# Two adapter layers, one dense: sixteen tile sums replaced by seven products of halves

## The chip, the cores and the metric

One Trainium2 chip. The program runs on all 8 NeuronCores, one batch of 512 tokens on each, with nothing passed between them. The metric is the device time of the slowest core in microseconds.

## The reference

Shapes are per core: `x` is 512 tokens by 2048.

```python
x = x + (x @ B0[id0].T) @ A0[id0].T                    # rank 16
x = x + (x @ W.T + bias) + scale[id1] * (x @ a1[id1].T) @ b1[id1].T
```

All in float32. W is 2048 x 2048, the same for every core.

## The kernel before

x lies transposed in SBUF: 16 input chunks of 128 partitions (inputs) by 512 tokens (`x_raw`). Each output tile of 128 outputs by 512 tokens is summed in a PSUM bank over the 16 input chunks. W^T comes in 32 chunks of 512 KB: 4 input chunks by 256 outputs (a pair of tiles).

To keep float32 accuracy with the float32r type of TensorE, each operand is split in a rounded part and a rest: ScalarE casts (`x_hi`, `w_hi`), VectorE subtracts (`x_lo`, `w_lo`), and each product is three matmuls, hi*hi, hi*lo, lo*hi (`three`, L586 to L588). The identity is added to the diagonal blocks of W on VectorE, so that the product holds the "x +" of layer two.

Order of the work. While x lands, TensorE multiplies raw x with the first pair of tiles (`second`, `three`), and z = B0 x is formed beside it (`z_part`, L598 and L599, both layers' small matrices stacked in `down`). The first pair is later mended with a small product G (`gc_part`, L607 and L608: A0 against W and a1, 288 and 256 columns). Then x1 = x + A0 z: sixteen matmuls `correction` (L626), each added to `x_raw` by VectorE (`add_x1`, L448), cast by ScalarE (`round_x1`, L319), split by VectorE (`rest_x1`, L453). z of layer two is z of raw x plus a 16 by 16 cross term (`cross_term`). Pairs 1 to 7 then run over x1 (L586 to L588), each tile closed by a rank matmul (`rank_side`, L592), and ScalarE moves the bank to a stage with the bias (`evacuate`, L325), which SP stores.

Queues: SP issues all loads of x (`load_x`, at most four ahead) and W (`load_w`, each waiting for the split of the chunk three before it) and all stores. GpSimd builds the identity, computes row numbers, gathers the adapter rows (`indirect_dma_start`, L558: B0 and A0, then a1, then `up`, which waits for `x_landed[-3]`), and splits six chunks of W (L573). ScalarE and VectorE follow orders written out by hand: x and W of the head as they land, `round_down`/`rest_down` (L300, L430), `round_A0_a`, `round_up` (L312), `rest_up` (L442, one ahead of z's rest at L494, one behind all corrections), then the x1 loop, then chunks 10 to 31 of W (`round_w` L292, `rest_w` L422; `w_lo` has six slots of 4 input chunks).

Of the kernel before, what the change touches and what calls it, by code (L numbers as in the profile page):

```python
# [4 lines left out]

P = 128
# [13 lines left out]


# [6 lines left out]
W_RAW = 3  # L36
W_SPLIT = 6

X_GROUPS = 10 * [1] + 3 * [2]
X_START = [sum(X_GROUPS[:g]) for g in range(len(X_GROUPS))]  # L40
X_GROUP_OF = [g for g, n in enumerate(X_GROUPS) for _ in range(n)]

FIRST_PIECES = [(0, 1), (1, 2), (2, 4), (4, 6), (6, 8), (8, 10), (10, 12)]
PIECE_OF = [i for i, (k, end) in enumerate(FIRST_PIECES) for _ in range(k, end)]
FIRST_CHUNKS = FIRST_PIECES[-1][1] // KQ

STAGE = 4

SCALE_COLS = 4


# [5 lines left out]

Z_LAG = 8

EARLY = 12  # L60

G_FIRST, G_EACH = 7, 3


GC_AT = 8
CROSS_AT = 8
# [4 lines left out]
def two_adapter_layers(  # L71
# [10 lines left out]
    with ExitStack() as ctx:  # L82
# [49 lines left out]
        cleared = sem("cleared")  # L132
        bias_landed = sem("bias_landed")
# [3 lines left out]
        x_landed = [sem(f"x_landed{g}") for g in range(len(X_GROUPS))]  # L137
        w_first_landed = [sem(f"w_first_landed{i}") for i in range(len(FIRST_PIECES))]
# [25 lines left out]
        g_rounded = sem("g_rounded")  # L164
        g_ready = sem("g_ready")
# [3 lines left out]
        z0_cleared = sem("z0_cleared")  # L169
        second_done = sem("second_done")  # L170
        correction_done = sem("correction_done")
        x1_added = sem("x1_added")
        x1_rounded = sem("x1_rounded")
        x1_ready = sem("x1_ready")
        tile_done = sem("tile_done")
        evacuated = sem("evacuated")
        stored = [sem(f"stored{s}") for s in range(STAGE)]

        def w_pieces(c):

            return len(FIRST_PIECES) + c + 1 - FIRST_CHUNKS

        def raw_piece(i):
            k, end = FIRST_PIECES[i]
            return w_raw[:, k // KQ, k % KQ:(end - 1) % KQ + 1]

        def w_wait(engine, c):

            slot = c % W_RAW
            engine.wait_ge(w_landed[slot], 16 * (c // W_RAW + (slot >= FIRST_CHUNKS)))  # L190

        def diagonal_chunk(c):

            p, q = divmod(c, QUARTERS)
            return q == PAIR * p // KQ

        W_BEFORE_Z = range(QUARTERS, W_SPLIT)
        W_BEHIND_X1 = {3: W_SPLIT, 7: W_SPLIT + 1, 11: W_SPLIT + 2, 14: W_SPLIT + 3}  # L200
        W_SPLIT_BY_X1 = W_SPLIT + len(W_BEHIND_X1)

        def split_by(p):


            return min(QUARTERS * (p + 1) - 1 + W_SPLIT, CHUNKS)
# [3 lines left out]
        @block.sync  # L210
        def _(sp):
            def load_x(g):
                k, n = X_START[g], X_GROUPS[g]
                sp.dma_start(x_raw[:, k:k + n], x_t[:, k:k + n]).then_inc(x_landed[g], 16)  # L214

            def load_first_w(i):
                k, end = FIRST_PIECES[i]
                sp.dma_start(raw_piece(i), w_t[k // KQ, :, k % KQ:(end - 1) % KQ + 1]  # L218
                             ).then_inc(w_first_landed[i], 16)

            def load_w(c):
# [12 lines left out]
            load_first_w(1)
            load_x(2)
            load_first_w(2)
            load_x(3)

            for g in range(4, len(X_GROUPS)):
                sp.wait_ge(x_landed[g - 4], 16)  # L240
                if g == 4:
                    load_first_w(3)
                if g == 6:
                    load_first_w(4)
                if g == 7:
                    load_first_w(5)
                if g == 9:
                    load_first_w(6)
                if g == 11:
                    load_w(3)  # L250
                load_x(g)
            sp.dma_start(bias_sb[:], bias_t).then_inc(bias_landed, 16)

            for c in range(QUARTERS, split_by(1) + W_RAW):
                load_w(c)
            for p in range(1, PAIRS):
                for c in range(split_by(p - 1) + W_RAW if p > 1 else CHUNKS, min(split_by(p) + W_RAW, CHUNKS)):
                    load_w(c)
                for t in range(PAIR * p if p > 1 else 0, PAIR * (p + 1)):
                    store(t)  # L260

            for s in range(STAGE):
                sp.wait_ge(stored[s], 16 * (KC // STAGE))

        @block.scalar
        def _(act):
            def round_x(g):
                k, n = X_START[g], X_GROUPS[g]
                act.wait_ge(x_landed[g], 16)
                nc.scalar.copy(x_hi[:, k:k + n], x_raw[:, k:k + n]).then_inc(x_rounded, 1)  # L270

            def round_first_w(i):
                k, end = FIRST_PIECES[i]
                act.wait_ge(w_first_landed[i], 16)
                if i < PAIR:
                    act.wait_ge(w_diag, i + 1)
                nc.scalar.copy(w_hi[:, k:end, 0:WIDTH], raw_piece(i)).then_inc(w_rounded, 1)  # L277

            def round_w(c):
                slot = c % W_SPLIT * KQ  # L280
                w_wait(act, c)
                if diagonal_chunk(c):
                    act.wait_ge(w_diag, PAIR + c // QUARTERS)

                before = c - W_SPLIT
                if 0 <= before < QUARTERS - 1:
                    act.wait_ge(gc_chunk_done, before + 1)
                elif before == QUARTERS - 1:
                    act.wait_ge(second_done, KC)
                elif before >= QUARTERS:  # L290
                    act.wait_ge(w_used, before - QUARTERS + 1)
                nc.scalar.copy(w_hi[:, slot:slot + KQ, 0:WIDTH], w_raw[:, c % W_RAW]  # L292
                               ).then_inc(w_rounded, 1)

            def round_down():

                for layer, landed, raw in ((0, ba0_landed, ba0_raw[:, 0]), (1, a1_landed, a1_raw[:])):
                    at = slice(layer * HALF, layer * HALF + 3 * RANK)
                    act.wait_ge(landed, 16)
                    nc.scalar.copy(down[:, :, at].rearrange("p k (g r) -> p k g r", r=RANK),  # L300
                                   raw.unsqueeze(2).to_broadcast([P, KC, 3, RANK])
                                   ).then_inc(down_rounded, 1)
# [51 lines left out]
            for c in W_BEFORE_Z:  # L354
                round_w(c)
# [420 lines left out]
```

## Time and profile before

| | |
|---|---|
| median of 3 runs | 224.12 us |
| lowest, highest | 222.58, 224.61 us |
| profiled execution, span of its slowest core (6) | 221.3 us |
| spans of its 8 cores | 217.3 to 221.3 us |
| mean granted clock of core 6 | 0.991 |
| TensorE busy | 206.5 us, 93%, 872 matmuls |
| VectorE busy | 81.7 us, 37% |
| ScalarE busy | 69.8 us, 32% |
| read from HBM, written | 22.43 MB, 4.19 MB |

The profiled execution is one run. Its own time is known by its span, from the first to the last instruction of the slowest core; the times of the runs also hold what lies around the span. Busy times of TensorE are those of overlapping, pipelined matmuls: the pitch from start to start is what a matmul costs. DMA waits appear as idle time of the engine that waits.

### The profile page before, as it was taken

Reading aid. Unit: us, or ns where it says so; the run is one execution under the profiler, and the core shown is the slowest. Engines: PE = TensorE matmul, PEld = TensorE weight load, DVE = VectorE, ACT = ScalarE, POOL = GpSimd, SP = SyncE. Lnnn points to the kernel's source line nnn. Section 1 sums busy time; section 2 is a strip of 40 time slices with the busy share of each in tenths; the row PEclk is TensorE's granted clock in tenths of the full one; section 3 lists DMA queues with packets and bytes.
Section 4 is the critical chain, followed back from the end, with each engine's and each line's share of the span. In section 5 each row is a group of like instructions: output and inputs, shape, how many; then the busy total and the mean of one; then the engine's idle time right before and its main releaser. Section 6 shows DMA issues by size and latency. Waiting matters only on the chain.

```text
span 221.3 us, 2146 instructions; the slowest of 8 cores (217.3 to 221.3 us)
## 1 busy us (share of the span) xinstructions
PE 206.5 (93%) x872; PEld 164.7 (74%) x872; DVE 81.7 (37%) x98; ACT 69.8 (32%) x93; POOL 25.4 (11%) x20
## 2 busy tenths in 40 slices
PE   6696969998999599999999999999999999999993
PEld 3484858976778378888888888888888888888882
DVE  1556652699999942222222222222222222000000
ACT  2547463554566443111311131113111311020101
POOL 2500205734444100000000000000000000000000
PEclk9999999999999969999999999999999999999999
DMA  5999997062123369522523243224422200020101
GB/s 75 260 241 323 238 301 250 0 190 68 45 82 95 95 186 306 175 95 95 190 95 98 95 175 110 95 98 137 147 94 93 98 3 0 0 95 0 50 0 47
DMA packets 9817, 26.76 MB, mean 121 GB/s; under 512 B 1264, under 2 KB 1520, under 8 KB 9680
## 3 DMA queue, kind: packets, MB, share of 16 engines
q1 hardware_dynamic: 9504, 25.18, 36.8%
q0 software_dynamic: 304, 1.45, 2.1%
q8 instruction: 7, 0.11, 0.2%
q14 instruction: 2, 0.02, 0.0%
HBM read 22.43 MB, written 4.19 MB: 120 GB/s over the span
## 4 chain that ended last, share of the span: by engine, by line
PE 69%; DVE 14%; DMA 11%; ACT 1%; SPq 1%; issue 1%; ACTq 0%
PE bank L586 21%; PE bank L587 21%; PE bank L588 21%; DMA x_raw<-x_t 11%; DVE x_lo L453 7%; DVE x_raw L448 4%; PE bank L592 2%; PE bank L599 1%; PE bank L598 1%; DVE up L442 1%; SPq L218 1%; PE bank L607 1%; SPq L214 1%; DVE x_lo L394 1%; PE bank L608 1%
## 5 line engine op out<-in xcount | busy, mean ns | idle before, releaser
L586 PE MATMUL bank<-x_hi,w_hi 128*128 128x512 f32 x254 | 101.6, 400 | 3.7 <-DVE x_lo L394 1.8
L587 PE MATMUL bank<-x_lo,w_hi 128*128 128x512 f32 x254 | 101.2, 398 | 0.0
L588 PE MATMUL bank<-x_hi,w_lo 128*128 128x512 f32 x254 | 100.7, 397 | 0.0
L586 PEld LDWEIGHTS bank<-x_hi,w_hi 128*128 128x128 f32 x254 | 48.2, 190 | 16.6 <-issue 2.6
L422 DVE TENSOR_TENSOR w_lo<-w_raw,w_hi 128x1024 fp32r<-128x1024 f32 x23 | 28.0, 1225 | 80.0 <-ACT w_hi L292 80.0
L588 PEld LDWEIGHTS bank<-x_hi,w_lo 128*128 128x128 f32 x254 | 48.4, 191 | 11.3
L587 PEld LDWEIGHTS bank<-x_lo,w_hi 128*128 128x128 f32 x254 | 48.5, 191 | 11.0
L292 ACT CAST w_hi<-w_raw 128x1024 fp32r<-128x1024 f32 x29 | 30.2, 1049 | 61.8 <-PE bank L588 58.7
L325 ACT ACTIVATE x_raw<-bank,bias_sb 128x512 f32<-128x512 f32 x16 | 10.3, 686 | 53.1 <-PE bank L592 53.1
L453 DVE TENSOR_TENSOR x_lo<-x_raw,x_hi 128x512 fp32r<-128x512 f32 x16 | 18.9, 1180 | 0.4 <-ACT x_hi L319 0.4
L573 POOL TENSOR_TENSOR w_lo<-w_raw,w_hi 128x1024 fp32r<-128x1024 f32 x6 | 16.2, 2694 | 20.1 <-ACT w_hi L292 20.0
L319 ACT CAST x_hi<-x_raw 128x512 fp32r<-128x512 f32 x16 | 9.9, 621 | 11.9 <-DVE x_raw L448 11.9
L394 DVE TENSOR_TENSOR x_lo<-x_raw,x_hi 128x512 fp32r<-128x512 f32 (+1 forms) x13 | 10.5, 814 | 8.6 <-ACT x_hi L270 8.5
L270 ACT CAST x_hi<-x_raw 128x512 fp32r<-128x512 f32 (+1 forms) x13 | 9.3, 717 | 10.0 <-DMA x_raw<-x_t 9.7
L448 DVE TENSOR_TENSOR x_raw<-bank,x_raw 128x512 f32<-128x512 f32 x16 | 10.8, 678 | 1.0 <-PE bank L626 1.0
L626 PE MATMUL bank<-z_rows,up 128*128 128x512 f32 x16 | 6.7, 421 | 1.2 <-DVE x_raw L448 1.2
L592 PE MATMUL bank<-z_rows,up 128*128 128x512 f32 x16 | 5.2, 398 | 2.5 <-DVE z_rows L527 2.5
L599 PE MATMUL bank<-x_lo,down 128*128 128x512 f32 x16 | 6.3, 392 | 0.0
L598 PE MATMUL bank<-x_hi,down 128*128 128x512 f32 x16 | 6.3, 391 | 0.0
L592 PEld LDWEIGHTS bank<-z_rows,up 128*128 128x128 f32 x16 | 3.0, 193 | 3.6 <-DVE up L442 2.9
L277 ACT CAST w_hi<-w_raw 128x512 fp32r<-128x512 f32 (+1 forms) x7 | 3.9, 557 | 5.0 <-DVE w_raw L401 3.2
L442 DVE SCALAR_TENSOR_TENSOR up<-up_raw,up 16x2048 fp32r<-16x2048 f32 x2 | 4.7, 2341 | 2.0 <-ACT up L312 2.0
(58 smaller groups left out, 65.3 us busy)
## 6 DMA issues: line engine op xcount, KB each, us to landing
w_raw<-w_t SPq DMA_DIRECT2D x29, 512.0 KB, 3.5
out_t<-x_raw SPq DMA_DIRECT2D x16, 256.0 KB, 2.2
x_raw<-x_t SPq DMA_DIRECT2D x10, 256.0 KB, 7.0
x_raw<-x_t SPq DMA_DIRECT2D x3, 512.0 KB, 8.4
w_raw<-w_t SPq DMA_DIRECT2D x5, 256.0 KB, 7.8
w_raw<-w_t SPq DMA_DIRECT2D x2, 128.0 KB, 5.6
ids<-ids_in POOLq DMA_DIRECT2D x1, 4.5 KB, 5.8
ba_raw<-ba_in,rows POOLq DMA_INDIRECT x1, 6.9
```

The costliest lines, as they stand in the source:

```text
L292: nc.scalar.copy(w_hi[:, slot:slot + KQ, 0:WIDTH], w_raw[:, c % W_RAW]).then_inc(w_rounded, 1)
L319: nc.scalar.copy(x_hi[:, k], x_raw[:, k]).then_inc(x1_rounded, 1)
L325: nc.scalar.activation(stage[:, t % STAGE], tile_bank(t)[:], ACT.Identity, bias=bias_sb[:, t:t + 1]).then_inc(evacuated, 1)
L394: nc.vector.tensor_tensor(x_lo[:, k:k + n], x_raw[:, k:k + n], x_hi[:, k:k + n].bitcast(F32), ALU.subtract).then_inc(x_ready, 1)
L422: nc.vector.tensor_tensor(w_lo[:, slot:slot + KQ], w_raw[:, c % W_RAW], w_hi[:, slot:slot + KQ, 0:WIDTH].bitcast(F32), ALU.subtract).then_ ...
L448: nc.vector.tensor_tensor(x_raw[:, k], correction_banks[k % 2][:], x_raw[:, k], ALU.add).then_inc(x1_added, 1)
L453: nc.vector.tensor_tensor(x_lo[:, k], x_raw[:, k], x_hi[:, k].bitcast(F32), ALU.subtract).then_inc(x1_ready, 1)
L573: nc.gpsimd.tensor_tensor(w_lo[:, slot:slot + KQ], w_raw[:, c % W_RAW], w_hi[:, slot:slot + KQ, 0:WIDTH].bitcast(F32), ALU.subtract).then_ ...
L586: nc.tensor.matmul(bank, w_hi[:, slot, at], x_hi[:, k], start=start, stop=False)
L587: nc.tensor.matmul(bank, w_hi[:, slot, at], x_lo[:, k], start=False, stop=False)
L588: return nc.tensor.matmul(bank, w_lo[:, slot, at], x_hi[:, k], start=False, stop=False)
L592: nc.tensor.matmul(tile_bank(t)[:], up[:, at], z_rows[:], start=False, stop=True).then_inc(tile_done, 1)
```

## The change

The product over x1 is made by seven products of quarters. Tokens are cut in halves (256), inputs in halves (8 chunks), outputs in halves (8 tiles). With A11, A12 the first tokens' two input halves, A21, A22 the second tokens', and B11 to B22 the quarters of W^T (first index inputs, second outputs):

```
S3 = A21 - A11, S1 = A21 - A22, S2 = A22 - S3, S4 = A12 - S2      (VectorE, in place in x_raw)
T1 = B11 + B12, T2 = T1 + B22, T3 = B12 + B22, T4 = T2 + B21      (VectorE, from chunks of W)
P1 = A11 B11   P2 = A12 B21   Q5 = S1 T1   Q3 = S4 B22
N6 = S2 T2     N7 = S3 T3     N4 = -A22 T4
```

Each product is 8 steps. A step takes one chunk of W or of a sum (4 input chunks by 256 outputs) through ScalarE's cast and VectorE's split, and has 4 x 2 x 3 = 24 matmuls of 128 x 256; two steps fill a bank (two tiles of 256 tokens side by side). P1 and P2, then N6, N7 and N4 go on in four banks, Q5 and Q3 in the other four. Output quarters are joined from banks and two stages by ScalarE (`save_p1`, `save_out11`) and VectorE (`save_q`, `save_v`, `save_out12`, `save_out22`, `save_out21`).

Gone: all products on raw x, G and its sums, the waits of x loads, GpSimd's six splits and its split of A0 (VectorE's now). Moved: both `rest_up` and the `up` cast ahead of z's rest; the gather of `up` waits for x chunk 5. Chunks of W are loaded 56 times (B12, B21 and B22 twice, B11 once), through six slots `w_raw`; B11 lands in `sums`, where T1, T2 and T4 are built up. GpSimd issues twelve of the sixteen stores, each of 256 KB. The diff is long; its core:

```diff
-W_RAW = 3
-W_SPLIT = 6
-X_GROUPS = 10 * [1] + 3 * [2]
+PRODUCTS = 7
+P1, P2, Q5, Q3, N6, N7, N4 = range(PRODUCTS)
+STEPS = HP * 2
+P1_ORDER = (0, 2, 1, 3, 4, 5, 6, 7)
+DIAGONAL = (0, 2, 5, 7)
+W_RAW = 6
+W_SPLIT = 5
+X_GROUPS = 16 * [1]
+T3_AHEAD = 2
+T4_AT = N7 * STEPS + 6
+EVICT_AT = 6
+X_AT = 4
...
+            for k in range(KC):
+                sp.dma_start(x_raw[:, k], x_t[:, k]).then_inc(x_landed[k], 16)
+            for i in P1_ORDER:
+                sp.dma_start(sums[:, i], w_t[chunk(i, 0, 0)]).then_inc(b11_landed[i], 16)
...
+                elif use < 5 * STEPS:
+                    i = (use - 3 * STEPS) // 2
+                    if use % 2 == 0:
+                        sp.wait_ge(w_ready, N7 * STEPS + i + 1)
+                    else:
+                        sp.wait_ge(t3_summed, i + 1)
...
+            for i in range(STEPS):
+                slot_free(t3_b12_use(i) - W_RAW)
+                load_raw(t3_b12_use(i), chunk(i, 1, 0))
+                slot_free(t3_b22_use(i) - W_RAW)
+                load_raw(t3_b22_use(i), chunk(i, 1, 1))
...
+            for k in range(KC):
+                round_x(k)
+                if k == DOWN_AT:
+                    round_down()
+                if k == DOWN_AT + 2:
+                    round_A0_a()
+                if k == C_AT + 2:
+                    save_c_lower()
+                if k == C_AT + 4:
+                    round_c()
+            round_up()
+            round_z0()
+            round_w(0)
+            round_x1(0)
...
+            rest_up(0)
+            rest_up(1)
+            dve.wait_ge(ident_ready, 1)
+            rest_z0()
+            diagonal_b11(P1_ORDER[0])
+            add_x1(0)
+            add_x1(1)
+            rest_x1(0)
+            rest_w(0)
...
+            add_x1(15)
+            rest_xop(P2, 0)
+            rest_w(7)
+            rest_xop(P2, 1)
+            dve.wait_ge(bias_landed, 16)
+            for n in range(STEPS, ALL_STEPS):
+                j, i = divmod(n, STEPS)
+                if j == Q3 and i in DIAGONAL:
+                    diagonal_b22(i)
+                rest_w(n)
+                if j == P2:
+                    sum_t1(i)
+                if j == Q3:
+                    sum_t2(i)
+                if n == P2 * STEPS + 1:
+                    sum_s3()
+                if n == P2 * STEPS + 2:
+                    sum_s1()
+                if n == P2 * STEPS + 7:
+                    sum_s2()
+                if n == Q5 * STEPS + 1:
+                    sum_s4()
+                if N7 * STEPS <= n + T3_AHEAD < N4 * STEPS:
+                    sum_t3(n + T3_AHEAD - N7 * STEPS)
+                if T4_AT <= n < T4_AT + STEPS:
+                    sum_t4(n - T4_AT)
...
+            pe.wait_ge(down_ready, 2)
+            for k in range(KC):
                 z_part(k)
+                if k == C_AT:
+                    c_parts()
...
+            for n in range(STEPS):
+                pe.wait_ge(w_ready, n + 1)
+                for kk in range(KQ):
+                    pe.wait_ge(xop_ready, P1_ORDER[n] % 2 * KQ + kk + 1)
+                    step_k(n, kk)
+                    if n == 0:
+                        correction(CORRECTIONS + kk)
...
+            for j in range(P2, PRODUCTS):
+                for i in range(STEPS):
+                    n = j * STEPS + i
+                    pe.wait_ge(w_ready, n + 1)
+                    pe.wait_ge(xop_ready, xops_to(j, i % 2))
...
+                    for kk in range(KQ):
+                        step_k(n, kk)
```

ScalarE's `round_w(n)` waits for `w_used` of step n - 5; `rest_w(n)` frees the slot of `w_raw` in P2, Q3's chunks are freed by `sum_t2`, N7's by `rest_w` (B12, in which T3 is made) and `sum_t3` (B22).

## Rows read from the trace of the kernel before

**Rows 1.** The page, the span in 40 equal slices
```profile
PE   6696969998999599999999999999999999999993
...
DVE  1556652699999942222222222222222222000000
...
PEclk9999999999999969999999999999999999999999
...
GB/s 75 260 241 323 238 301 250 0 190 68 45 82 95 95 186 306 175 95 95 190 95 98 95 175 110 95 98 137 147 94 93 98 3 0 0 95 0 50 0 47
```

**Rows 2.** The page, the chain of waits that ended last, by engine
```profile
PE 69%; DVE 14%; DMA 11%; ACT 1%; SPq 1%; issue 1%; ACTq 0%
```

**Rows 3.** Timeline of VectorE around z: start, length, instruction, idle before it
```profile
42.03 0.68 DVE L494 TENSOR_TENSOR z_rows<-bank,z_rows 16x512 fp32r<-16x512 f32 x1 [0.47 <-ACT z_rows L358]
43.41 0.69 DVE L448 TENSOR_TENSOR x_raw<-bank,x_raw 128x512 f32<-128x512 f32 x1 [0.70 <-PE bank L626]
```

**Rows 4.** A stretch: length, busy (count) of PE, PEld, DVE, ACT, POOL; clock, DMA, GB/s
```profile
80.00:120.00 40.00, 40.00 (x173) 32.48 (x172) 9.34 (x9) 9.68 (x11) 0.00 (x0) 0.99 0.49 155
```

**Rows 5.** Timeline of TensorE, matmuls of 288 and 256 columns
```profile
45.32 0.28 PE L608 MATMUL bank<-w_lo,A 128*128 128x256 f32 x1
45.44 0.30 PE L607 MATMUL bank<-w_hi,A 128*128 128x288 f32 x1
...
45.94 0.39 PE L626 MATMUL bank<-z_rows,up 128*128 128x512 f32 x1
```

**Rows 6.** DMA issues: size, median us from issue to landing
```profile
w_raw<-w_t SPq DMA_DIRECT2D x29, 512.0 KB, 3.5
out_t<-x_raw SPq DMA_DIRECT2D x16, 256.0 KB, 2.2
...
x_raw<-x_t SPq DMA_DIRECT2D x3, 512.0 KB, 8.4
...
a_raw<-a_in,rows POOLq DMA_INDIRECT x1, 9.0
...
up_raw<-up_in,rows POOLq DMA_INDIRECT x1, 13.2
```

**Rows 7.** Timeline of the head: the second gather, casts of ScalarE
```profile
9.69 1.18 POOL L558 DMA_INDIRECT a_raw<-a_in,rows  x1 [0.30 <-issue]
...
18.65 0.62 ACT L270 CAST x_hi<-x_raw 128x512 fp32r<-128x512 f32 x1 [0.55 <-DMA x_raw<-x_t]
19.17 0.83 ACT L300 CAST down<-ba_raw 128x768 fp32r<-128x768 f32 x1
```

**Rows 8.** Groups by line and shape: busy us, mean ns, idle before
```profile
L292 ACT CAST w_hi<-w_raw 128x1024 fp32r<-128x1024 f32 x29 | 30.2, 1049 | 61.8 <-PE bank L588 58.7 <-DMA w_raw<-w_t 3.1
...
L573 POOL TENSOR_TENSOR w_lo<-w_raw,w_hi 128x1024 fp32r<-128x1024 f32 x6 | 16.2, 2694 | 20.1 <-ACT w_hi L292 20.0
...
L442 DVE SCALAR_TENSOR_TENSOR up<-up_raw,up 16x2048 fp32r<-16x2048 f32 x2 | 4.7, 2341 | 2.0 <-ACT up L312 2.0
```

**Rows 9.** Timeline of TensorE inside the slice whose granted clock is low
```profile
79.07 0.63 PE L587 MATMUL bank<-x_lo,w_hi 128*128 128x512 f32 x1
79.50 0.63 PE L588 MATMUL bank<-x_hi,w_lo 128*128 128x512 f32 x1
```

**Rows 10.** Timeline of VectorE back to back
```profile
63.83 0.67 DVE L453 TENSOR_TENSOR x_lo<-x_raw,x_hi 128x512 fp32r<-128x512 f32 x1
64.43 0.41 DVE L416 TENSOR_TENSOR w_raw<-w_raw,ident 128x256 f32<-128x256 f32 x1
64.76 0.67 DVE L448 TENSOR_TENSOR x_raw<-bank,x_raw 128x512 f32<-128x512 f32 x1
65.36 2.29 DVE L453 TENSOR_TENSOR x_lo<-x_raw,x_hi 128x512 fp32r<-128x512 f32 x1
...
76.09 3.50 DVE L422 TENSOR_TENSOR w_lo<-w_raw,w_hi 128x1024 fp32r<-128x1024 f32 x3
```

**Rows 11.** Timeline of the last 4 us
```profile
217.94 0.69 ACT L325 ACTIVATE x_raw<-bank,bias_sb 128x512 f32<-128x512 f32 x1 [10.69 <-PE bank L592]
```

More of the change, by code:

```diff
@@ L35 @@
 CHUNKS = PAIRS * QUARTERS
-W_RAW = 3
-W_SPLIT = 6
-X_GROUPS = 10 * [1] + 3 * [2]
[L40 to L47, printed above, removed]
+PRODUCTS = 7
+P1, P2, Q5, Q3, N6, N7, N4 = range(PRODUCTS)
+HT = TOK // 2
+KH = KC // 2
+HP = PAIRS // 2
+STEPS = HP * 2
+ALL_STEPS = PRODUCTS * STEPS
+P1_ORDER = (0, 2, 1, 3, 4, 5, 6, 7)
[3 more added lines that the diff above has]
+X_GROUPS = 16 * [1]
+DOWN_AT = 5
+C_AT = 9
+CORRECTIONS = 3
 SCALE_COLS = 4
@@ L252, in _, with load_raw @@
-            sp.dma_start(bias_sb[:], bias_t).then_inc(bias_landed, 16)
[L254 to L263, printed above, removed]
+            def load_raw(use, c):
+                sp.dma_start(raw(use), w_t[c]).then_inc(w_landed[use % W_RAW], 16)
@@ L279, in round_w, with round_x @@
[L279 to L293, printed above, removed]
+            def round_x(k):
+                act.wait_ge(x_landed[k], 16)
+                if k >= KH:
+                    act.wait_ge(z_stepped, k - KH + 1)
+                nc.scalar.copy(xs_hi[:, k % KH], x_raw[:, k]).then_inc(x_rounded, 1)
@@ L536, in _ @@
+            for n in range(1, HP):
+                save_out21(n)
         @block.gpsimd
@@ L581, in _ @@
+            for n in range(HP):
+                t = KC // 2 + PAIR * n
+                pool.wait_ge(out22_saved, n + 1)
+                pool.dma_start(out_t[:, t:t + PAIR, HT:TOK], q_out[:, n]).then_inc(out22_stored, 16)
         @block.tensor
         def _(pe):
-            def three(bank, k, slot, tile, start):
-                at = slice(tile * P, (tile + 1) * P)
-                nc.tensor.matmul(bank, w_hi[:, slot, at], x_hi[:, k], start=start, stop=False)
-                nc.tensor.matmul(bank, w_hi[:, slot, at], x_lo[:, k], start=False, stop=False)
-                return nc.tensor.matmul(bank, w_lo[:, slot, at], x_hi[:, k], start=False, stop=False)
@@ new lines, in c_parts @@
+            def c_parts():
+                pe.wait_ge(A0_ready, 1)
+                pe.wait_ge(a_ready, 1)
+                for k in range(KC):
+                    last = nc.tensor.matmul(c_bank[:, 0:2 * RANK], A0[:, k], a_ops[:, k],
+                                            start=k == 0, stop=k == KC - 1)
+                last.then_inc(c_done, 1)
+            def correction(k):
+                if k >= CORRECTIONS:
+                    pe.wait_ge(x1_added, k - CORRECTIONS + 1)
+                nc.tensor.matmul(correction_banks[k % CORRECTIONS][:], up[:, k * P:(k + 1) * P], z_rows[:],
@@ L644, in _, with rank_side @@
+            def rank_side(j, n, o_half, rows_in, done=None):
+                for h in range(PAIR):
+                    t = o_half * (KC // 2) + PAIR * n + h
+                    last = nc.tensor.matmul(product_bank(j, n)[:, h * HT:(h + 1) * HT], up[:, t * P:(t + 1) * P],
+                                            rows_in, start=False, stop=True, skip_group_check=True)
+                if done is not None:
+                    last.then_inc(done, 1)
             pe.wait_ge(cleared, 2)
             for n in range(WARM_UP):
-                nc.tensor.matmul(gc_bank[:], cross[:], z_rows[:], start=n == 0, stop=n == WARM_UP - 1)
```

892 lines of the change are left out of this document (498 added, 394 removed).

## The prediction

> **What bounds the kernel now.** I read the slices first: TensorE stands at 9 tenths in every slice but the last from the fifteenth on, VectorE at 9 in slices 9 to 14 only, and the granted clock is full but for one slice [rows 1]. The chain of waits says the same in shares: TensorE 69%, VectorE 14%, DMA 11% [rows 2]. The reader is to see three stretches. Until about 43 us the kernel lives on loads and small setup; the low-rank rows z of the first layer are ready at 42.7 (42.03 + 0.68), and the first added x1 starts at 43.4, 0.7 us later [rows 3]. From there to about 76 us VectorE is the bound (its busy digits), at two operations per input chunk. From 80 us on TensorE never rests: 173 matmuls in 40 us, so 0.231 us for each of 512 columns [rows 4]. What an edit of TensorE's work is worth is read there; what VectorE gets more to do counts before it.
>
> **TensorE's work.** Before: 16 output tiles x 16 input chunks x 3 = 768 full matmuls, 177 us at 0.231. After: 7 products x 8 steps x 24 = 1344 matmuls of 256 columns, plus 40 of them for the rank rows. All hangs on what one of 256 costs, weight load included. The old kernel shows it: matmuls of 288 and 256 columns in turn, one of 256 starts at 45.32 and its successor at 45.44, hence 0.12, and four lie between 45.44 and 45.94: 0.125 on average over 288 and 256 [rows 5]. Splitting the average by columns gives 0.119 for 256 and 0.131 for 288. I take 0.119. Ends: 0.115 (half of 0.231) and 0.125 (the average of the pair as a floor for any matmul). A step of 24 is then 2.86 us, a product 22.8, and each product keeps a fixed part that was paid half as often before: 1384 x 0.119 = 165 us against 181 for the 768 and 16 rank matmuls. So only some 16 us are saved on paper, and not the 22 of one eighth of 177.
> The Trainium skill (TensorE: Matmul & The Clock Gate, back-to-back issue gap) has N/2.4 + 2.5 ns, which would be 109 ns at 256 columns; the trace's 119 does not agree, and by the page 992 matmuls would take 10 us less than in my sum.
>
> **The head, up to z.** The old kernel multiplied raw x while it landed; the new one only forms z, so TensorE's real work starts after z. The chain, step by step:
> - The second gather (a1) is issued at 9.69 and takes 9.0 us: 18.7 [rows 6, 7]. ScalarE's order holds every later x behind its cast. The gather for `up` is now issued once x chunk 5 is there, about 12, and lands 13.2 later, 25: before it is needed.
> - ScalarE: cast of a1 0.83, then x6, x7, the A0 casts (1.0 and 0.4) and x8 to x11 (0.62 each, a new one every 0.52): 24.3 [rows 7, 8]. TensorE starts z at 20.0. It has idled since its warm-up, so five steps of two matmuls go at half clock, 0.43 each [rows 9], and five at 0.23: 26.6. The 16 small matmuls for c behind z step 9 have 32 columns, which no row has: between 0.2 us (by columns) and 1.9 (as 256 columns); I take 1.0. ScalarE's save of c waits for them: 27.9, 0.25 more, and x12, x13, the c round trip to VectorE and x14, x15 end at 31.2.
> - `up` is cast in 2.0: 33.2. Both rest_up (2.34 each, 16 partitions by 2048) [rows 8] now stand ahead of z's rest: 37.9, where one of the two lay behind before. z's rest: **38.5**. Bounds: 35.5 (no cold clock, c free) to 43 (the gathers land 3 to 4 us later behind sixteen x loads queued at once).
>
> **Products P1 and P2: VectorE is the bound.** Back to back, VectorE starts an operation of 512 elements every 0.60 us, of 256 every 0.33, and three of 1024 take 3.50, so 1.13 each after the first [rows 10]. GpSimd's tensor operations are gone, and with them stalls like that of 2.29 us [rows 10]; GpSimd had split six chunks at 2.7 us each [rows 8], which VectorE now does too.
> - P1: 16 adds of x1 9.6; 8 halves of x 2.6; 8 weight splits 9.0; 4 diagonals 1.3; z of layer two 0.6; the x operand of P2 2.3. Sum 25.4.
> - P2: 8 splits 9.0; 8 sums T1 9.0; S3, S1, S2 of 2048 elements at 2.27 (the row for 2048 is 2.34) 6.8; the x operand of Q5 2.3. Sum 27.1. TensorE needs 23.8 here, so it idles.
> - 0.7 from z to the first add, as before [rows 3]; 1.1 for the split of step 16, with which Q5 starts. Waits: add 15 is followed by a ScalarE cast of 1.05 that nothing covers, and corrections issued behind six matmuls each cost VectorE some 1.8 in all. TensorE idled about 5 us ahead of P1, so its first 3.4 us or so (it ran cold from 77.6 to 81 before, 0.43 a matmul) [rows 9] run at half clock, and the adds wait for it: 1.5.
> Sum 0.7 + 25.4 + 27.1 + 1.1 + 1.1 + 1.8 + 1.5 = **58.7**. Bounds 55 (no waits) to 63 (every hand-over costs 0.1 more).
>
> **Q5 to N4: TensorE is the bound.** VectorE against TensorE, per product: Q5 14.3 against 23.8; Q3 (8 splits, 8 sums T2, 4 diagonals, operand, 7 saves) 24.5 against 24.8; N6 16.7 against 22.8; N7 (8 splits, six T3 with diagonals, two T4, operand, saves) 24.1 against 22.8; N4 18.3 against 23.8. Five split slots let VectorE run four steps, 11.4 us, ahead; Q5 and N6 fill that lead, N7 takes 1.3 of it. ScalarE needs 8 weight casts of 1.05 and two operand casts per product [rows 8]: 10.5, hidden. So 5 x 192 + 8 + 16 + 8 = 992 matmuls at 0.119: **118.0**. With the ends 0.115 and 0.125: 114 to 124.
>
> **The weights' slots.** Traffic grows by 11 to 12 MB (56 chunks of 0.52 MB against 32); the slices show 323 GB/s at most [rows 1]. P2 is safe: its last chunk is asked for 8 us ahead. N7 is tight. Chunk pair i (from 3 on) may load only when VectorE has split step i - 3, and T3(i) is made one split later. So two steps take the landing L of a pair plus two operations of 1.13 and some 0.6 of save or diagonal. A lone chunk lands in 3.5 [rows 6], and a second one at 300 GB/s 1.8 after: L = 5.4, 8.2 us for two steps, 4.1 for one against TensorE's 2.86. Over the five steps this eats (4.1 - 2.86) x 5 = 6.2 of a lead of 9 (the 11.4 less one cast and one split). Cost nothing, with some 1 us in hand after N7's operand casts (1.3 late). Each further us of L above 5.9 costs 2.5.
>
> **The end.** After the last rank matmul two VectorE saves of 256 (0.8), the issue 0.35 and the landing of a store, 2.2 [rows 6]: 3.5. Before, the last eviction began at 217.94 [rows 11] and the span ended 3.4 later. The same.
>
> **Sum.** 38.5 + 58.7 + 118.0 + 3.5 = 218.7 us of span, against 221.3. The median of the runs, 224.12, is 2.8 above the span; with the same 2.8 the time is **221.5 us**, 1.2% below. So about 16 us saved in multiplying, and some 13 given back: TensorE did real work under the loads before, and idles in P1 and P2 now. A measurement here can tell about 1% from no change.
>
> **Rivals.**
> - Rival A, the matmul of 256 columns scales with its columns. Place: the TensorE-bound 992. At 0.115 they take 114: 4 us less, 217.5. For it: the 512-column pitch is itself 17 ns above its 213 of streaming, so part may go with columns. Against: the pairs average 0.125 where half of 0.231 for every 256 columns makes 0.123. A head without cold clock goes the same way, to 215.
> - Rival B, slower: the slot wait in N7 decides. For it: under full queues an x load of the same 512 KB took 8.4 to land [rows 6], and in N7 ten chunks and a megabyte of stores fall into some 20 us, 315 GB/s. At L = 8.4 the wait costs 2.5 x 2.5 = 6.3: 227.8. Against: 3.5 is the median of 29 landings. It decides from L = 7 on, where it eats the forecast gain.
> - Rival C, each small matmul has a floor of about 0.125 set by its weight load. 992 x 0.006 = 6: 227.5. Then the products save nearly nothing, the change doesn't do what it says, and step length in N6 shows it: 3.0 instead of 2.86.
>
> **How the numbers follow.** Forecast 0.42, own range 218.5 to 224.5 (0.24 of it faster by over 1%, 0.18 within). Rival A with the shorter head 0.26, all faster. Rival B 0.20, of which 0.04 mild and within 1%. Rival C 0.12, half of it within 1% (0.05), 0.07 slower. Together faster 0.50, same 0.27, slower 0.23. Range for 8 in 10: 214.5 (A and a short head) to 229 (B or C with half of the other).
>
> **What would show it.** Right: z ready near 38.5; VectorE at 9 tenths over P1 and P2 and TensorE at 7 or 8; Q5's first matmul near 97; TensorE without idle from there, steps of 2.86; no wait of VectorE on w_raw landings in N7. Wrong: idle of TensorE behind VectorE or DMA in N7 (B), steps of 3.0 (C) or 2.76 (A); z ready after 42; a cold clock beyond the first product.

## The result, and the profile after

The changed kernel takes 228.48 us (median of 6 runs, 225.91 to 230.48) where the kernel before took 223.88 beside it (6 runs, 222.58 to 224.61): a ratio of 1.013, 95% interval 1.009 to 1.017. This ratio and all below are taken over the executions in the faster of the chip's two states (three of the six here, median 226.72 us), the medians of times over all. The kernel is slower by about 1.3%; forecast was 221.5, 1.2% faster. The profiled execution took 226.72 us, the span of its slowest core (6) was 224.9, against 218.7 in the sum. The lines below are of core 6 where nothing else is said.

The page of the kernel after, its slices (as in [rows 1]), and its chain of waits (as in [rows 2]):

```profile
PE   5009942899999979989999999999999975999993
DVE  2529279798889999999889898999945479899921
PEclk9755985589999999999999999999999998899998
GB/s 160 247 330 303 347 332 316 275 6 0 0 4 103 251 318 287 337 350 39 3 95 184 172 111 93 96 0 3 154 272 252 211 221 203 265 278 160 73 116 47
PE 53%; DVE 19%; DMA 17%; issue 4%; ACT 4%; SPq 0%; POOL 0%; DVEq 0%; ACTq 0%; POOLq 0%
```

TensorE now has three holes: before 39 us; a shallow one in P2 (7 tenths in the slice at 79 us, 8 in that at 96 us); and one at 180 to 191 us, where it drops to 7 and 5 tenths. In front of the last one, at 163 to 180 us, VectorE is down to 4, 5 and 4: it isn't the bound there, it waits. DMA's part of the chain rose from 11% to 17%, VectorE's from 14% to 19%. The products as stretches (length, busy of PE, PEld, DVE, ACT, POOL, clock, DMA share, GB/s); in order: z to P1's first matmul, P1, P2, Q5 to N6, N7, N4:

```profile
36.50:40.19 3.69, 1.62 (x4) 0.84 (x4) 3.24 (x6) 1.85 (x3) 0.00 (x0) 0.50 1.00 313
...
40.19:69.73 29.54, 29.37 (x206) 28.16 (x207) 25.38 (x36) 15.88 (x22) 0.00 (x0) 0.90 0.12 45
...
69.73:96.69 26.96, 24.52 (x203) 24.02 (x201) 26.43 (x22) 14.76 (x21) 2.27 (x3) 1.00 0.92 281
96.69:168.60 71.91, 71.91 (x601) 71.91 (x601) 62.55 (x69) 30.53 (x32) 2.17 (x3) 1.00 0.37 118
168.60:197.21 28.61, 24.80 (x194) 24.40 (x193) 20.10 (x22) 8.22 (x8) 2.18 (x3) 0.94 0.72 234
197.21:221.30 24.09, 24.09 (x202) 23.91 (x200) 17.90 (x22) 6.32 (x6) 2.17 (x3) 1.00 0.45 139
```

Read the second column against the first. In P2 VectorE is busy 26.43 of 26.96 us: it is the bound. From Q5 to N6 TensorE is busy for the whole 71.91, and 600 matmuls make 0.120 us for each. In N7 it idles 28.61 - 24.80 = 3.8 us, and nobody else is full: VectorE 20.10 of 28.61, DMA 0.72. What ends its waits stands in the timeline of VectorE (in brackets: idle before, and what ended it):

```profile
166.26 1.22 DVE L581 TENSOR_TENSOR w_raw<-w_raw 128x1024 f32<-128x1024 f32 x1 [3.27 <-DMA w_raw<-w_t]
167.40 1.22 DVE L568 TENSOR_TENSOR w_lo<-w_raw,w_hi 128x1024 fp32r<-128x1024 f32 x1
170.45 1.23 DVE L581 TENSOR_TENSOR w_raw<-w_raw 128x1024 f32<-128x1024 f32 x1 [1.82 <-DMA w_raw<-w_t]
...
175.91 1.23 DVE L581 TENSOR_TENSOR w_raw<-w_raw 128x1024 f32<-128x1024 f32 x1 [2.51 <-DMA w_raw<-w_t]
...
180.44 1.23 DVE L581 TENSOR_TENSOR w_raw<-w_raw 128x1024 f32<-128x1024 f32 x1 [1.71 <-DMA w_raw<-w_t]
...
186.08 1.23 DVE L581 TENSOR_TENSOR w_raw<-w_raw 128x1024 f32<-128x1024 f32 x1 [1.55 <-DMA w_raw<-w_t]
```

Each line L581 is a sum T3, and each waits for its pair of chunks: 10.9 us in all. From 150 to 200 us SyncE, which issues these loads, itself waits for VectorE's splits (46.2 us in 8 waits), so a pair is asked for as soon as its slots are free. The pair of T3(3) may be asked for when split 40 (the first of N7) ends (158.44 + 1.22 = 159.66) and is there at 166.26: 6.6 us. That of T3(5) follows the split that starts at 167.40: from 168.62 to 175.91, 7.3. The other three give 7.4, 7.0 and 7.3. TensorE two steps later:

```profile
184.59 0.38 PE L820 MATMUL bank<-xs_hi,w_hi 128*128 128x256 f32 x1 [1.43 <-DVE w_lo L568]
...
187.44 0.28 PE L824 MATMUL bank<-xs_hi,w_lo 128*128 128x256 f32 x1
190.09 0.58 PE L820 MATMUL bank<-xs_hi,w_hi 128*128 128x256 f32 x1 [2.38 <-DVE w_lo L568]
190.47 0.41 PE L822 MATMUL bank<-xs_lo,w_hi 128*128 128x256 f32 x1
190.69 0.41 PE L824 MATMUL bank<-xs_hi,w_lo 128*128 128x256 f32 x1
```

The two waits are 1.43 and 2.38 us. Behind the second the matmuls come every 0.21 instead of 0.12 us: the granted clock stood at half (1.2 GHz), and this step took 4.2 us instead of 2.9. So N7 is 28.6 long and not 8 x 2.88 = 23.0: 3.8 of idle, 1.4 of half clock, the rest at the restarts. N7 also makes most of the spread between the cores. Beyond 23.0, N7 took 0.9, 4.0, 1.3, 3.4, 1.1, 4.8, 5.6 and 5.6 us on cores 0 to 7, and the spans are 219.7, 223.3, 218.3, 221.9, 220.6, 224.1, 224.9 and 224.6.

The head, in timelines of TensorE, ScalarE and VectorE:

```profile
24.18 1.85 PE L793 MATMUL bank<-a_ops,w_lo 128*128 128x32 f32 x16
25.89 0.47 PE L785 MATMUL bank<-xs_hi,w_hi 128*128 128x512 f32 x1
...
36.57 1.62 PE L800 MATMUL bank<-z_rows,up 128*128 128x512 f32 x3 [5.77 <-DVE up L514]
```
```profile
26.07 0.18 ACT L348 COPY c_lower<-bank 64x32 f32<-64x32 f32 x1 [4.56 <-PE bank L793]
...
29.01 2.00 ACT L357 ACTIVATE up<-p_up 128x2048 fp32r<-128x2048 f32 x1
```
```profile
31.04 4.71 DVE L514 SCALAR_TENSOR_TENSOR up<-p_up,up 16x2048 fp32r<-16x2048 f32 x2 [1.03 <-ACT up L357]
35.79 0.68 DVE L521 TENSOR_TENSOR z_rows<-bank,z_rows 16x512 fp32r<-16x512 f32 x1
```

z is ready at 36.5 [rows 3: 42.7 before]. But ScalarE stands 4.56 us until c is there (its 16 matmuls stand in TensorE's order behind the first ten z steps and end at 25.89), and everything to z is queued behind it.

### The profile page after: what moved, and what is told of

The parts are those of the page before. It is cut to its first block, busy times and chain, and to the rows that moved or that the text cites. A ratio compares the mean times of both kernels' runs of the same rounds, so it can differ in the third digit from the quotient of the medians.

```text
span 224.9 us, 3513 instructions; the slowest of 8 cores (218.3 to 224.9 us)
## 1 busy us (share of the span) xinstructions
PE 192.6 (86%) x1456; PEld 184.6 (82%) x1456; DVE 175.7 (78%) x202; ACT 94.0 (42%) x116; POOL 14.5 (6%) x25
## 4 chain that ended last, share of the span: by engine, by line
PE 53%; DVE 19%; DMA 17%; issue 4%; ACT 4%; SPq 0%; POOL 0%; DVEq 0%; ACTq 0%; POOLq 0%
PE bank L820 16%; PE bank L824 15%; PE bank L822 15%; DMA w_raw<-w_t 12%; DVE w_lo L568 7%; DMA ba_raw<-ba_in,rows 3%; DVE sums L573 2%; DMA ids<-ids_in 2%; PE bank L785 2%; PE bank L832 2%; DVE w_raw L581 2%; PE bank L800 2%; PE bank L786 2%; DVE x_raw L532 1%; DVE up L514 1%
## 5 line engine op out<-in xcount | busy, mean ns | idle before, releaser
L820 PE MATMUL bank<-xs_hi,w_hi 128*128 128x256 f32 x448 | 129.3, 289 | 8.4 <-DVE w_lo L568 8.2
L822 PE MATMUL bank<-xs_lo,w_hi 128*128 128x256 f32 x448 | 128.1, 286 | 0.0
L824 PE MATMUL bank<-xs_hi,w_lo 128*128 128x256 f32 x448 | 128.1, 286 | 0.0
L820 PEld LDWEIGHTS bank<-xs_hi,w_hi 128*128 128x128 f32 x448 | 87.4, 195 | 10.6 <-DVE w_lo L568 10.5
L822 PEld LDWEIGHTS bank<-xs_lo,w_hi 128*128 128x128 f32 x448 | 87.4, 195 | 0.7
L824 PEld LDWEIGHTS bank<-xs_hi,w_lo 128*128 128x128 f32 x448 | 87.3, 195 | 0.0
L414 ACT CAST w_hi<-sums 128x1024 fp32r<-128x1024 f32 x32 | 33.2, 1049 | 32.4 <-DVE sums L589 14.2
L568 DVE TENSOR_TENSOR w_lo<-sums,w_hi 128x1024 fp32r<-128x1024 f32 x32 | 38.6, 1217 | 1.8 <-ACT w_hi L414 1.8
L476 DVE TENSOR_TENSOR xs_lo<-x_raw,xs_hi 128x512 fp32r<-128x512 f32 x16 | 10.6, 687 | 10.7 <-ACT xs_hi L330 10.6
L581 DVE TENSOR_TENSOR w_raw<-w_raw 128x1024 f32<-128x1024 f32 x8 | 9.8, 1222 | 10.9 <-DMA w_raw<-w_t 10.9
L785 PEld LDWEIGHTS bank<-xs_hi,w_hi 128*128 128x128 f32 x16 | 4.0, 249 | 16.1 <-DVE w_hi L483 12.8
L384 ACT ACTIVATE xs_hi<-x_raw 128x1024 fp32r<-128x1024 f32 x12 | 12.7, 1056 | 7.1 <-DVE x_raw L532 4.9
L589 DVE TENSOR_TENSOR sums<-sums,w_raw 128x1024 f32<-128x1024 f32 x8 | 9.7, 1218 | 0.9 <-DMA w_raw<-w_t 0.9
L576 DVE TENSOR_TENSOR sums<-sums,w_raw 128x1024 f32<-128x1024 f32 x8 | 9.7, 1219 | 0.0
L573 DVE TENSOR_TENSOR sums<-sums,w_raw 128x1024 f32<-128x1024 f32 x8 | 9.7, 1216 | 0.0
```

What stands on the lines that cost most here:

```text
L384: nc.scalar.mul(xs(xs_hi, j)[:, at], x_operand[j][:, at], -1.0 if j == N4 else 1.0).then_inc(xop_rounded, 1)
L414: nc.scalar.copy(w_hi[:, n % W_SPLIT], operand(n)).then_inc(w_rounded, 1)
L568: nc.vector.tensor_tensor(w_lo[:, n % W_SPLIT], operand(n), w_hi[:, n % W_SPLIT].bitcast(F32), ALU.subtract).then_inc(w_ready, 1)
L573: nc.vector.tensor_tensor(sums[:, i], sums[:, i], raw(b12_use(i)), ALU.add).then_inc(t1_summed, 1)
L581: nc.vector.tensor_tensor(raw(t3_b12_use(i)), raw(t3_b12_use(i)), raw(t3_b22_use(i)), ALU.add).then_inc(t3_summed, 1)
L785: nc.tensor.matmul(z_bank[:], down[:, k], xs_hi[:, k % KH], start=k == 0, stop=False)
```

## The experiments

"N7 over 23.0" is the length of product N7 less 8 x 2.88. Kernels that ran on one chip share the runs of the kernel before. The first four shared one, b0, e4, e6 and e7 a second, and e5, e8, e9 and the repeat of e7 a third. Of these the changed kernel itself ran on the first alone, so the others can be set against it only across chips.

**e0, the changed kernel again.** No edit.

> The changed kernel once more, as the yardstick of the runs beside it. Both theories: TensorE starts Q5 near 96.7 us on every core and stands still only in N7, steps 4 to 6, by 1 to 8 us depending on the core; ratio to the kernel before 1.01 to 1.02.

229.99 against 224.99: 1.022 (1.018 to 1.026). Q5 starts at 94.9 to 96.9 on all cores. N7 over 23.0 is 0.3 to 8.1. On two cores it is 1.5 with no idle of TensorE at all: there the granted clock stood at 0.81 for a part of it. Such stretches also make Q5 some 1.2 us longer than in the first trace. So most of the loss again lies in N7, but not all of what came on top. This is the yardstick of the next three.

**e1, two more pairs of slots.** The pairs of T3(3) and T3(4) land in parts of x's buffer that are no longer read, so the pairs are asked for earlier and `w_raw` has fewer to take.

```diff
+        T3_IN_RAW = (0, 1, 2, 5, 6, 7)
+        x_slots = [x_raw[:, KH:KH + KQ, 0:HT], x_raw[:, KH + KQ:KC, 0:HT],
+                   x_raw[:, 0:KQ, HT:TOK], x_raw[:, KQ:KH, HT:TOK]]
...
+                if i not in T3_IN_RAW:
+                    sp.wait_ge(xop_ready, xops_to(Q3 if i == 3 else N6, 1))
+                    for h in range(2):
+                        to = 2 * (i - 3) + h
+                        sp.dma_start(x_slots[to], w_t[chunk(i, 1, h)]).then_inc(x_slot_landed[to], 16)
+                    continue
```

> Chunk pairs 3 and 4 of T3 land in the two areas of x_raw that are free by then, so pairs 5 to 7 may be asked for three splits ahead instead of one. Bytes and sums are the same. Theory (the wait for a slot, latency): VectorE's wait for w_raw falls from 10.9 us to under 2, TensorE does not idle in N7, all cores end within 1.5 us of each other, the slowest near 219 us of span, 5 to 6 less than the changed kernel, ratio to before 0.98 to 0.99. Rival (bandwidth of the loads in N7): the same bytes have to come in the same 25 us, so at least 3 us of idle stay in N7 and the ratio stays above 1.00.

225.90: 1.0025 (0.998 to 1.007), 4.1 us less than e0. N7 on core 6:

```profile
168.30:193.10 24.80, 24.80 (x195) 24.80 (x194) 24.16 (x25) 10.30 (x10) 2.91 (x4) 0.87 0.80 261
```

TensorE has no idle left here nor in N7 of any other core. The loads come at 261 GB/s and a DMA share of 0.80, where the changed kernel stood still at 234 and 0.72: about the same bytes (6.5 and 6.7 MB), only asked for earlier, are hidden. The distance of the request decides, and too little bandwidth falls. VectorE's wait at T3 is 1.1 us on the slowest core, and on core 6 there is none. N7 over 23.0 is 1.5 to 1.9 on all cores, of another kind: the granted clock of this stretch is 0.87 (see the end). The waits went as expected, the time not quite: the yardstick on this chip was 1.022 and not 1.013, the gain on it is 4.1 us where 5 to 6 were named, and the cores end within 2.9 us of each other and not 1.5.

**e8, one slot fewer.** The same mechanism from the other side.

```diff
-W_RAW = 6
+W_RAW = 5
```

> One slot of w_raw fewer, so in N7 the second chunk of a pair may be asked for only right ahead of its own sum. Theory (the distance of the request decides): each of the steps 3 to 7 of N7 needs a landing of 4 to 5 us plus two operations of 1.13, 6 to 7 us for a step of 2.88; TensorE idles 8 us more in N7 than with six slots, and P2 loses 1 to 5 us as well; ratio 1.06 or more. Rival (bytes decide): N7 as with six slots within 2 us, ratio below 1.035.

245.93: 1.097 (1.081 to 1.113). N7 over 23.0 is 17 to 24, P2 over 23.0 is 4.4 to 5.5 (3.3 to 4.1 in e0). The waits of its slowest core (us in total, times, longest):

```profile
DVE w_raw L581 <- DMA w_raw<-w_t: 27.3, 6, 5.4
```

10.9 us of waiting became 27.3. Direction and place as the slot theory has them, the size about twice the one expected: it counted the distance alone. On the slowest core N7 is 23.6 over, and 15.7 of it are idle time of TensorE. Most of the other 7.9 is the half clock behind new stops, which was not in the theory: the trace shows three stretches of 6.8 us at it, in which TensorE was busy for 14.2 us, so by an estimate 7 us were lost to the clock.

**e2, c behind z.** The 16 matmuls of c, its save and its sums are moved behind the last x chunk.

```diff
-                if k == C_AT:
-                    c_parts()
+            c_parts()
-                if k == C_AT + 2:
-                    save_c_lower()
-                if k == C_AT + 4:
-                    round_c()
...
+            save_c_lower()
+            round_c()
```

> The 16 small matmuls for c go behind the last z step, where TensorE idles 5.8 us, and ScalarE's and VectorE's part of c goes behind the up cast. Theory (ScalarE's wait of 4.6 us for c held back x chunks 12 to 15): z is ready at 32 instead of 36.5, everything behind moves by 4 to 5 us, ratio lower by 0.02 than that of the changed kernel. Rival (x's landing or the z steps bind anyway): z ready at 35 or later, ratio lower by less than 0.007.

226.94: 1.008 (1.004 to 1.012), 3.05 us less than e0. P1 starts at 36.2 to 38.5 instead of 39.6 to 41.6. ScalarE's wait in front of the last x chunks is gone. On the slowest core z is ready at 33.9 where 32 was expected; VectorE now waits 0.78 us for c between the two halves of `up`, which is a part of what is missing. So c in the middle of the x chunks, priced at 1.0 us of TensorE, cost 3 us of the path, by ScalarE's order.

**e3, the sum S2 two steps later, in Q5.** S4 follows it one step later than before.

```diff
-                if n == P2 * STEPS + 7:
+                if n == Q5 * STEPS + 1:
                     sum_s2()
-                if n == Q5 * STEPS + 1:
+                if n == Q5 * STEPS + 2:
                     sum_s4()
```

> The sum S2 (2.3 us of VectorE) goes from the end of P2 behind the split of Q5's second step, S4 one step later. Theory (VectorE bounds up to Q5's first split, and has time from Q5 on): Q5 starts 2.2 us earlier, at 94.5, and no step of Q5 waits over 0.5 us; ratio lower by 0.01. Rival (the debt only moves): steps 2 and 3 of Q5 wait for their splits by some 2 us together, ratio unchanged.

230.35: 1.023 (1.018 to 1.028), as e0. Q5 starts at 94.3 to 97.6 (94.9 to 96.9 in e0), some 0.5 us earlier at best. The expectation fell: in the changed kernel (core 6) P2's last step itself starts at 92.3 and ends at 95.4, ahead of Q5 at 96.7, so at most 1.3 us was to be had, and N7 (0.9 to 9.0 over 23.0 here) covers what came of it.

**e5, P2 without its sums.** T1 is left out but for one column, so Q5, and through T2 and T4 also N6 and N4, multiply with other weights, and the result is not that of the reference; P2's own weights and TensorE's work are the same.

```diff
-                nc.vector.tensor_tensor(sums[:, i], sums[:, i], raw(b12_use(i)), ALU.add).then_inc(t1_summed, 1)
+                nc.vector.tensor_tensor(sums[:, i, 0, 0:1], sums[:, i, 0, 0:1], raw(b12_use(i))[:, 0, 0:1], ALU.add
+                                        ).then_inc(t1_summed, 1)
```

> Leaves out the sums T1 = B11 + B12 but for one column of each (the loads, the waits and all else stay), so VectorE has 8.6 us less to do in P2. Theory (VectorE bounds P2): P2 takes 23 to 24 us instead of 26 to 27, Q5 starts 3 us earlier, near 93.5. Rival (the landing of the chunks bounds P2 too: ScalarE waited 12 us for w_raw there): P2 keeps 25.5 us or more, and its late steps wait for ScalarE's casts.

P2 on core 3, first of the changed kernel, then of e5 (another chip):

```profile
69.50:95.90 26.40, 24.57 (x203) 24.07 (x201) 26.40 (x22) 14.92 (x21) 2.27 (x3) 1.00 0.95 279
```
```profile
69.70:94.40 24.70, 24.70 (x202) 24.70 (x202) 18.71 (x21) 14.04 (x20) 2.04 (x3) 0.94 0.94 302
```

VectorE falls from 26.40 of 26.40 to 18.71, TensorE now never idles, and the DMA moves 302 instead of 279 GB/s: VectorE bounds P2, not the loads, although ScalarE waits for `w_raw` there (11.2 us on this core, and still 10.7 in e5). The gain is the smaller for a stretch of 6.7 us at a granted clock of 0.81 in e5's P2. The time, 227.46 against 224.69, has an interval of its ratio of 0.992 to 1.037 and tells nothing: N7 over 23.0 is 0.2 to 6.5.

**b0, the kernel before, for its clock.** No edit.

> The kernel before, profiled once on the chip of the runs beside it, to see which granted clocks its TensorE gets there. Theory (the stretches at a granted clock of 0.81 that appear on some chips and not on the first belong to the chip): its steady part shows such stretches as well, with a pitch above 0.231. Rival (they come with the changed kernel's denser work): none here, clock 0.99 as in the trace of before.

224.18, spans 215.2 to 222.1, mean clock 0.989 to 0.998. It ran on the second chip, where the traces show no stretch at 0.81, so the question it was for stays open.

**e4, TensorE kept busy in the head.** More matmuls on data that nobody uses, at the start and behind z.

```diff
-WARM_UP = 7
+WARM_UP = 52
+WARM_THEN = 22
...
+            for n in range(WARM_THEN):
+                nc.tensor.matmul(second[3][:], down[:, 0], xs_hi[:, KH - 1], start=n == 0, stop=n == WARM_THEN - 1)
```

> Matmuls on data that nobody reads fill TensorE's idle in the head: 45 more ahead of z, 22 behind it; nothing else changes. Theory (half clock in z and P1 costs time): z's steps take 0.46 instead of 0.85, P1's first step 4.5 to 5 instead of 6.4, Q5 starts 3 us earlier, ratio lower by 0.012. Rival (VectorE and ScalarE bind there, cold or not): P1's first step is shorter, but Q5 starts less than 1 us earlier.

225.22 against 223.31 (medians): 1.0042 (1.0005 to 1.0079), at a mean clock of 0.98 to 0.99 in the trace instead of 0.93 to 0.97 in the first one of the changed kernel. P1 starts at 37.0 to 39.7, is 4.7 to 6.2 over 23.0 (6.1 to 6.6 in the changed kernel), and Q5 starts at 91.6 to 95.3. In the mean of the cores Q5 starts 3.1 us earlier, as named: 2.2 of them come before P1 and 0.8 in it, where P1's first step takes 4.6 to 6.3 us. That compares two chips. What it is worth in time is not shown, since the changed kernel didn't run on this one.

**e6, e1 with c behind z and S2 later.** c gets a bank of its own, so that only the cross term waits for it.

```diff
-        z_bank, c_bank = second[0], second[1]
+        z_bank, c_bank = second[0], first[3]
...
+            sum_c()
...
+            rest_c()
...
-            pe.wait_ge(c_ready, 1)
```

> Slots in x_raw as in the run on slots, c behind z in a bank that nothing else uses until P1's step 6 (VectorE's part of c then lies in P1's waits), S2 and S4 later. Theory (the gains are independent): N7 without a wait for weights, P1 starts at 36 to 37, Q5 at 92, span near 215, ratio to before 0.98. Rival (one gain opens the wait for another): the earlier start of P2 makes its chunks late (they are asked for at the same distance as before), Q5 starts after 93.5 and the ratio stays above 0.99.

216.66 against 223.31: 0.970 (0.967 to 0.974). It is faster than the kernel before, and its slowest execution (217.31) is faster than any of the changed kernel on its chips (225.91). P1 starts at 35.3 to 36.9, Q5 at 90.1 to 92.2, N7 over 23.0 is 0.0 on every core, and the spans lie within 2.1 us (212.6 to 214.7) where those of the kernel after lay within 6.6. N7 of its slowest core:

```profile
164.00:187.00 23.00, 23.00 (x194) 23.00 (x193) 22.23 (x23) 10.33 (x10) 2.18 (x3) 1.00 0.80 261
```

261 GB/s without a wait: the kernel after had stood still at 234.

**e7, e6 and e4 together** (`WARM_UP` 52, `WARM_THEN` 10).

> The kernel of the run beside it with filling matmuls ahead of z and 10 behind c. Theory: as with the filling alone, 2 to 3 us less than the run beside it, ratio 0.97. Rival: the same as the run beside it within 0.005, or slower, if the longer work of TensorE brings lower granted clocks.

0.968 (0.965 to 0.971). Mean clocks went from 0.93 to 0.98 in e6 to 0.97 to 0.99, the ratio by 0.002 only, which is within the intervals, as the rival has it. With c out of the way, the half clock in the head costs nothing that can be measured. That its slower pitch lies beside VectorE's and ScalarE's work is the likely reason, not a measured one.

**e7 again, and e9, half of `up` later.** e9 is e7 with the second `rest_up` moved into P1, and the corrections use 64 rows of `up`.

```diff
-            rest_up(1)
...
+            rest_up(1)
...
-                nc.tensor.matmul(correction_banks[k % CORRECTIONS][:], up[:, k * P:(k + 1) * P], z_rows[:],
+                nc.tensor.matmul(correction_banks[k % CORRECTIONS][:], up[0:HALF, k * P:(k + 1) * P], z_rows[0:HALF],
```

> The kernel with slots, c, S2 and filling once more, as the yardstick beside it and on another chip. Expected: ratio 0.965 to 0.975, Q5 near 90, no wait for weights in N7; on a chip whose granted clock falls to 0.81 in stretches up to 0.985.

> On the kernel with slots, c, S2 and filling: the second rest_up (2.34 us) goes from ahead of z into P1 (as in the kernel before, where it lay behind), and the corrections read only the 64 rows of layer one. Theory (VectorE bounds P1 and P2, so the order of its work is worth only the waits it fills): P1 starts 2.2 us earlier, Q5 less than 1 us earlier, ratio within 0.005 of the run beside it. Rival (the head is a chain of its own): Q5 and the end 2 us earlier, ratio 0.01 lower.

e7: 221.53 against 224.69 (medians; no interval). It is less of a gain than on the second chip, with granted clocks of 0.81 in stretches of up to 15.2 us. e9: 229.00. P1 starts at 32.9 to 35.4, in the mean 1.5 us earlier than in e7, but is 10 to 17 us over 23.0 instead of 6. The test was spoilt by its own edit: the 64-row matmuls are dearer. In e9:

```profile
49.63 0.28 PE L844 MATMUL bank<-xs_hi,w_lo 128*128 128x256 f32 x1
49.84 0.49 PE L820 MATMUL bank<-z_rows,up 64*128 64x512 f32 x1
50.26 0.50 PE L825 MATMUL bank<-z_rows,cross 128*128 128x512 f32 x1
```

and the correction over 128 rows in e7:

```profile
47.68 0.28 PE L842 MATMUL bank<-xs_hi,w_lo 128*128 128x256 f32 x1
47.80 0.39 PE L818 MATMUL bank<-z_rows,up 128*128 128x512 f32 x1
48.03 0.28 PE L838 MATMUL bank<-xs_hi,w_hi 128*128 128x256 f32 x1
```

From the matmul ahead to the one behind it takes 0.63 us (49.63 to 50.26) instead of 0.35 (47.68 to 48.03). Sixteen of these make 4.5 us, about as much as P1 lost on the best core. On core 3, where it lost 11 us, the half clock also lasted to 48.2 us instead of 40.2, and VectorE waited 9.9 us for corrections instead of 1.8; these two aren't told apart. Where `up` is best split stays open.

## Why the prediction was wrong

The sum was 6.2 us short of the span: 36.5 + 60.2 + 124.6 + 3.6 = 224.9 against 38.5 + 58.7 + 118.0 + 3.5.

**The step that failed: "The weights' slots".** Its value was "L = 5.4", from the median landing of a lone chunk before, 3.5 [rows 6], and the cost "nothing". Measured L is 6.6 to 7.4. 3.5 was read in a kernel whose DMA share was 0.49 from 80 to 120 us [rows 4]; after the change the median of one chunk is 6.8:

```profile
w_raw<-w_t SPq DMA_DIRECT2D x48, 512.0 KB, 6.8
```

The mechanism and the rest of the step were right: split 40 ends 8.9 us ahead of its use in N7 (9 was said), and "each further us of L above 5.9 costs 2.5" gives 3.3 us at 7.2, where 3.8 of idle were measured. Not in the step was what the wait does to the clock, 1.4 us more. So rival B came true, with a chance of 0.20, at an L between the step's 5.4 and its own 8.4. The 8.4 us of x loads under full queues [rows 6] was the row nearer to N7's traffic than the 3.5, and the case had been argued in the rival. e1 (the waits gone, the same traffic), e6 (none left) and e8 (waits up to 27.3) show the cause by taking it away and by adding to it.

**The sign.** N7 cost 5.6 us on the slowest core. Without it the span would have been 219.3, 2.0 below the 221.3 of before. That the other terms together were good to 0.6 us is in part luck: the head was 2.0 too long in the sum, P1 and P2 1.5 and the rest of TensorE's work 1.0 too short. With the slots mended, but on a chip with granted clocks of 0.81, e1 came out level with the kernel before (1.0025).

**The head.** z came at 36.5, not 38.5: the gathered rows were cast from 14.84 and 15.67 on, where the step had them land at 18.7, and c's matmuls could start at 24.18, where it had 26.6. That hid a miss the other way. c's 16 matmuls took 1.71 us (24.18 to 25.89), inside the bounds of 0.2 to 1.9 and above the 1.0 taken. More than that, ScalarE stood 4.56 us in front of its save of c. The step holds such a stand, 3.3 us by its own numbers (24.3 to 27.6), but prices only the matmuls and doesn't ask what another place for c would save; e2 priced that at 3.05 us. These matmuls come every 0.107 us, hardly less than those of 256 columns: what bounds them isn't their columns. By the Trainium skill (TensorE: Matmul & The Clock Gate, LDWEIGHTS) a weight load takes its columns over 1.2, in ns, an estimate of 107 for 128, which agrees with the pitch; that the load bounds them is an argument, no run here changed it.

**P1 and P2.** 60.2 against 58.7. VectorE was busy 3.24 + 25.38 + 26.43 = 55.1 us where the step had 25.4 + 27.1 + 1.1 = 53.6, and the remaining 5.1 equal the 0.7 + 1.1 + 1.8 + 1.5 of waits and clock that it named, in their sum; they weren't measured one by one. That VectorE is the bound in P2, e5 showed. "P2 is safe" from the loads held.

**Q5 to N4.** Q5, Q3 and N6 had no idle, as said, and a step took 2.88 us. The pitch is 0.120 (71.91 over 600), not 0.119: 1.0 us over 992 matmuls. With it rivals A (0.115) and C (0.125) fall. Of the signs, "Q5's first matmul near 97" (96.7) came, by the two misses that cancel; "z ready near 38.5" (36.5) and "TensorE at 7 or 8" over P1 and P2 didn't: it was busy 29.37 of 29.54 and 24.52 of 26.96 us. "No wait of VectorE on w_raw landings in N7" failed, and idle of TensorE there, the sign named for B, came.

**What stays open:** why the ratio was 1.013 at first and 1.022 in e0, in part the clock of 0.81, in part N7, which is 0.3 to 8.1 us over 23.0 on the cores of one run; why it varies so between cores; and why e6 gained more on its chip than e1, e2 and e3 did together on theirs. The changed kernel as it was didn't run on e6's chip, so how much of e6's gain is the chip isn't known.

## What to carry to other kernels

Price a prefetch by the distance between request and use against a landing under the traffic of that place, not against the median of a quieter kernel; where it doesn't reach, a dead buffer lent as a slot gives the distance back (e1, 4 us), with no engine made faster. A scheme with fewer but smaller products saves less than its count (1344 x 0.120 = 161 us against 768 x 0.231 = 177), and loses its rest in the first place where an engine stands behind a side product in a fixed order, as ScalarE did behind c (e2, 3 us). With both mended and one sum moved, it was worth 3% against the kernel before, on one chip (e6).

## What was not expected of the hardware

- A third granted clock. In the traces of e0 to e3, and on the chip of e5, e8 and e9, there are stretches of 3.7 to 17.4 us at 0.81. The first trace of the changed kernel and those of the second chip have none. A stretch of e0, core 1, at the end of P2:

```profile
95.50:98.50 3.00, 2.20 (x17) 1.99 (x16) 3.00 (x4) 2.40 (x4) 1.02 (x2) 0.81 1.02 285
```

  They come on pairs of cores (0 and 1, 2 and 3, and so on). In e2, between 90 and 100 us, cores 0 and 1 stand at 0.81, and cores 2 and 3 of the same die have no such stretch in the whole trace. Core 0, then core 2:

```profile
90.00:100.00 10.00, 10.00 (x76) 9.82 (x75) 10.00 (x8) 7.61 (x11) 1.82 (x3) 0.81 0.92 323
90.00:100.00 10.00, 8.20 (x66) 7.79 (x66) 10.00 (x8) 7.83 (x13) 2.21 (x3) 1.00 0.98 334
```

  Such stretches cost e1 1.5 to 1.9 us in N7 alone. The Trainium skill (TensorE: Matmul & The Clock Gate, Seeing it yourself) has this state: a peak-current limit takes a whole die to 13/16, and holds it while the load lasts. The level agrees. The whole die doesn't, by these rows, nor does the holding in the traces: in e0, core 1, the clock came back after 15.2 us in the middle of Q5. The second chip isn't free of low clocks either: in two of e4's ten executions two cores had a mean of 0.81 to 0.82 over the whole run, with 0.90 to 0.92 on the other two of their die, and in one of e7's four two cores had 0.86. No trace of these is there.
- The idle of 2.4 us in N7 was followed by half clock in the step behind it (0.21 instead of 0.12 a matmul), the idle of 1.4 before it was not. The length of one idle doesn't settle it: in N7 of e3 half clock came behind an idle of 1.8 us (core 3) and not behind one of 2.9 (core 5).
- A matmul over 64 rows between those over 128 costs 0.63 us from its forerunner to its successor instead of 0.35.
